# Square sums of two units through one constant stationary matrix in a spectral convolution

**Profiler page.** How to read it: one execution, slowest core, us unless ns; L and a number is a source line. 1 busy time by engine, 2 the same in 40 slices (tenths; PEclk the granted TensorE clock), 3 DMA queues, 4 the chain that set the end, 5 groups by cost and what they waited for, 6 DMA issues and landing times.

```text
span 2894.2 us, 90920 instructions
## 1 busy us (share of the span) xinstructions
PE 2329.6 (80%) x39936; PEld 2225.8 (77%) x39936; DVE 1600.4 (55%) x2310; ACT 1107.1 (38%) x1169; POOL 306.6 (11%) x1241
## 2 busy tenths in 40 slices
PE   7999999999999934545554454456999999999999
PEld 7999999999999934444444444456998888988988
DVE  5555555555555423534444444445776766766767
ACT  2444444444444424343334333332332323322323
POOL 2323323232332200000000000000000000000000
PEclk9999999999999966656576666657999999999999
DMA  7666777666677698989999998989999999999998
GB/s 196 194 201 191 210 223 209 194 193 191 194 225 218 169 218 282 319 284 318 298 289 292 322 290 287 306 270 342 358 367 378 370 369 375 385 361 365 372 374 310
DMA packets 385278, 818.14 MB, mean 283 GB/s; under 512 B 9744, under 2 KB 140816, under 8 KB 370576
## 3 DMA queue, kind: packets, MB, share of 16 engines
q1 hardware_dynamic: 318608, 741.81, 76.4%
q10 hardware_dynamic: 66272, 70.29, 8.9%
HBM read 541.53 MB, written 270.53 MB: 281 GB/s over the span
## 4 chain that ended last, share of the span: by engine, by line
PE 76%; issue 11%; DMA 9%; ACT 1%; SPq 1%; ACTq 1%; DVE 1%; POOL 0%; DVEq 0%; POOLq 0%
PE ps L961 17%; PE ps L869 16%; PE ps L882 16%; PE ps L973 13%; PE ps L936 12%; DMA wring<-L_conv_weights_imag_dram 7%; PE ps L896 1%; PE ps L898 1%; DMA f_spectrum<-arena 1%; ACTq L770 1%; DMA g_spectrum<-arena 1%; ACT arena L802 1%; PE ps L897 1%; DMA arena<-f_spectrum 0%; DMA wring<-in_x_dram 0%
## 5 line engine op out<-in xcount | busy, mean ns | idle before, releaser
L936 PE MATMUL ps<-arena,wring 128*32 128x64 f32 x16640 | 448.8, 296 | 476.4 <-issue 364.9
L936 PEld LDWEIGHTS ps<-arena,wring 128*32 128x32 f32 x16640 | 417.5, 168 | 507.6 <-issue 499.4
L961 PE MATMUL ps<-tab,arena 128*64 128x128 f32 x8192 | 515.3, 280 | 47.0 <-issue 33.7
L869 PE MATMUL ps<-tab,wring 128*128 128x128 f32 x4096 | 538.9, 277 | 13.8 <-ACT arena L735 11.8
L746 ACT ACTIVATE arena<-ps,stat 128x390 f32<-128x390 f32 (+1 forms) x384 | 342.6, 893 | 490.4 <-PE ps L882 490.4
L848 ACT ACTIVATE arena<-ps,small 128x1024 f16<-128x1024 f32 x256 | 285.2, 1114 | 629.7 <-PE ps L961 629.7
L882 PE MATMUL ps<-tab,arena 128*128 128x130 f32 x4096 | 522.1, 275 | 0.2 <-DVE arena L575 0.2
L961 PEld LDWEIGHTS ps<-tab,arena 128*64 128x64 f32 x8192 | 453.1, 139 | 74.0 <-issue 48.3
L869 PEld LDWEIGHTS ps<-tab,wring 128*128 128x128 f32 x4096 | 496.2, 193 | 14.1 <-issue 14.1
L690 DVE SCALAR_TENSOR_TENSOR arena<-ps,small,arena 128x1024 f16<-128x1024 f32 x256 | 328.6, 1284 | 293.1 <-ACT arena L848 293.1
L882 PEld LDWEIGHTS ps<-tab,arena 128*128 128x128 f32 x4096 | 489.7, 191 | 0.5 <-ACT arena L735 0.4
(11 more groups left out here) (34 smaller groups left out, 464.5 us busy)
## 6 DMA issues: line engine op xcount, KB each, us to landing
wring<-in_x_dram SPq DMA_DIRECT2D x128, 1024.0 KB, 14.6
out_dram<-wring SPq DMA_DIRECT2D x63, 2048.0 KB, 17.1
wring<-L_conv_weights_real_dram SPq DMA_DIRECT2D x32, 2080.0 KB, 18.2
wring<-L_conv_weights_imag_dram ACTq DMA_DIRECT2D x32, 2080.0 KB, 22.1
g_spectrum<-arena SPq DMA_DIRECT2D x32, 2080.0 KB, 22.3
arena<-g_spectrum SPq DMA_DIRECT2D x128, 520.0 KB, 11.5
f_spectrum<-arena SPq DMA_DIRECT2D x30, 2080.0 KB, 13.5
arena<-f_spectrum SPq DMA_DIRECT2D x15, 4160.0 KB, 27.2
```

The lines of the kernel that those rows point to most:

```text
L869: ins = nc.tensor.matmul(ps_t[n][:, c * P:c * P + P], x1[j % XR][:, 4 * n + c], dft_h, start=True, stop=True)
L936: ins = nc.tensor.matmul(ps_g[(m * GPQ + n) % 4][OH * k:OH * k + OH, y - n * GK], w_sb[:, m % 2, :, k * KY + y], planes[:, s::2 - s, k, :, ...
L961: ins = nc.tensor.matmul(ps_v[n % 2][KH * r:KH * r + KH, b, :, o], g3[:, s, o, n * CB + b, r:r + KH], table.rearrange("p (h m) -> p h m", ...
```

**Old kernel.**

- median of 3 runs: 2899.74 us (2896.87 to 2903.57)
- profiled execution, time: 2896.14 us
- profiled execution, span: 2894.2 us
- TensorE matmul busy: 2329.6 us (80%)
- VectorE busy: 1600.4 us (55%)
- ScalarE busy: 1107.1 us (38%)
- GpSimd busy: 306.6 us (11%)
- mean granted TensorE clock: 0.872

**Computes.**

```python
def _gn(v, G=32, eps=1e-5):
    g = v.reshape(B_, G, C_ // G, H_, W_)
    m = jnp.mean(g, axis=(2, 3, 4), keepdims=True)
    s = jnp.var(g, axis=(2, 3, 4), keepdims=True)
    return ((g - m) / jnp.sqrt(s + eps)).reshape(v.shape)

x_freq = jnp.fft.rfft2(x, norm='ortho')              # x is (32, 64, 128, 128) f32
x_seg = x_freq[:, :, :64, :].reshape(B, 64, 4, 16, 65)
out_top = jnp.einsum('bihxy,hioxy->bohxy', x_seg, w)  # w: (4, 64, 64, 16, 65) complex
x_out = jnp.fft.irfft2(pad(out_top), s=(128, 128), norm='ortho')
return x + (x_out + bias)                            # the conv is applied to _gn(x)
```

**Change tried.** A group's variance needs the sum over its rows of M2 (the `bn_stats` second moments) and of the squared difference of the even and odd means. Before, both are spread by GpSimd to 128 columns (16 copies per group) and are the stationary operands of matmuls with a one-column moving operand, two for each unit. After, GpSimd combines them into one value per row, unit and group (16 columns for both units); one matmul with a constant 128x128 stationary matrix sums it over the rows, so that every partition holds all 16 sums. VectorE multiplies them by a mask that is 1 for the partition's own group, and reduces over the groups. EPS is added by GpSimd in `variance` instead of by VectorE. VectorE waits for the tables ahead of its first step, since the mask is among them.

```diff
-            ROWS_STEPS = 2
+            ROWS_STEPS = 4
 # GpSimd, row_sums
                 tt(row_diff, me, mo, ALU.subtract).then_inc(rows_step, 1)
+                tt(row_m2, m2e, m2o, ALU.add)
                 tt(row_sum, spread(me), spread(mo), ALU.add)
-                tt(row_m2, spread(m2e), spread(m2o), ALU.add)
                 pool.wait_ge(rows_step, q * ROWS_STEPS + 1)
-                tt(row_dd, spread(row_diff), spread(row_diff), ALU.mult).then_inc(rows_step, 1)
+                tt(row_q, row_diff, row_diff, ALU.mult).then_inc(rows_step, 1)
+                pool.wait_ge(rows_step, q * ROWS_STEPS + 2)
+                tt(row_diff, row_q, row_const, ALU.mult).then_inc(rows_step, 1)
+                pool.wait_ge(rows_step, q * ROWS_STEPS + 3)
+                tt(row_q, row_m2, row_diff, ALU.add).then_inc(rows_step, 1)
 # GpSimd, variance
-                tt(tc, ta, consts[:, PER_16], ALU.mult).then_inc(var_step, 1)
+                tt(tc, ta, consts[:, PER_16], ALU.mult)
+                tt(d2, inner, consts[:, EPSILON], ALU.add).then_inc(var_step, 1)
...
-                tt(var, ta, inner, ALU.add).then_inc(var_step, 1)
+                tt(var, ta, d2, ALU.add).then_inc(var_step, 1)
 # VectorE, column_stats
-                nc.vector.tensor_scalar(inner, ps_q, EPS, None, ALU.add).then_inc(s_read, 1)
+                nc.vector.tensor_tensor(inner_of, ps_q, own_group.unsqueeze(1).to_broadcast([P, 2, 8]), ALU.mult)\
+                    .then_inc(q_read, 1)
+                dve.wait_ge(q_read, q + 1)
+                nc.vector.tensor_reduce(inner, inner_of, mybir.AxisListType.X, ALU.add).then_inc(s_read, 1)
 # VectorE, ahead of its first step
+            dve.wait_ge(tab_loaded, 16)
             steps_of(dve, step)
 # TensorE, turn_rows
                 for e in range(2):
-                    nc.tensor.matmul(ps_s[:, e], spread(row_sum[:, e]), ident, start=True, stop=True)
-                    nc.tensor.matmul(ps_q[:, e:e + 1], spread(row_m2[:, e]), ones_col, start=True, stop=False)
-                    ins = nc.tensor.matmul(ps_q[:, e:e + 1], spread(row_dd[:, e]), diff_col, start=False, stop=True)
+                    nc.tensor.matmul(ps_s[:, e], row_sum[:, e].rearrange("p g n -> p (g n)"), ident,
+                                     start=True, stop=True)
+                ins = nc.tensor.matmul(ps_q.rearrange("p e g -> p (e g)"), ones,
+                                       row_q.rearrange("p e g -> p (e g)"), start=True, stop=True)
                 ins.then_inc(s_done, 1)
```

More of the change, by code:

```diff
@@ L92, in spectral_conv_kernel @@
         views = []
-        for n in (P, NC, NC, P, P, P, P, 1, 1, 2):
+        for n in (P, NC, NC, P, P, P, P, P, 8, 2):
             views.append(tab[:, at:at + n])
             at += n
-        dft_h, dft_wr, dft_wi, ident, inv_r, inv_i, inv_w, ones_col, diff_col, dc_mask = views
+        dft_h, dft_wr, dft_wi, ident, inv_r, inv_i, inv_w, ones, own_group, dc_mask = views
         wring = ctx.enter_context(nc.sbuf_tensor("wring", [P, 2 * OH * WK * KY], fp32))
@@ L128, in spectral_conv_kernel @@
         t_sb = arena[:, 3 * PLANE:3 * PLANE + TR * XU].rearrange("p (s n m) -> p s n m", s=TR, m=P)
-        stat = ctx.enter_context(nc.sbuf_tensor("stat", [P, 1080], fp32))
+        stat = ctx.enter_context(nc.sbuf_tensor("stat", [P, 620], fp32))
         at = 0
         cols = []
-        for n in (2 * 2 * 8 * 6, 16, 256, 256, 256, 12, 2, 2, 2, 2, 2, 2, 2, 2, 2, 2, 16, 16, 8):
+        for n in (2 * 2 * 8 * 6, 16, 256, 16, 16, 12, 16, 2, 2, 2, 2, 2, 2, 2, 2, 2, 16, 16, 32, 2):
             cols.append(stat[:, at:at + n])
@@ L137, in spectral_conv_kernel @@
         st = cols[0].rearrange("p (s e g v) -> p s e g v", s=2, e=2, g=8)
-        row_diff = cols[1].rearrange("p (e g) -> p e g", e=2)
-        row_sum, row_m2, row_dd = (t.rearrange("p (e g n) -> p e g n", e=2, g=8) for t in cols[2:5])
+        row_sum = cols[2].rearrange("p (e g n) -> p e g n", e=2, g=8)
+        row_diff, row_m2, row_q = (cols[n].rearrange("p (e g) -> p e g", e=2) for n in (1, 3, 4))
+        inner_of = cols[6].rearrange("p (e g) -> p e g", e=2)
         sp_st = cols[5].rearrange("p (e v) -> p e v", e=2)
-        inner, var, sd, rs0, ms, d2, f2, ta, tb, tc = cols[6:16]
+        var, sd, rs0, ms, d2, f2, ta, tb, tc = cols[7:16]
         rstd, dc = cols[16:18]
-        consts = cols[18].rearrange("p (n m) -> p n m", n=4)
+        consts = cols[18][:, 0:10].rearrange("p (n m) -> p n m", n=5)
+        row_const = cols[18][:, 16:32].rearrange("p (e g) -> p e g", e=2)
+        inner = cols[19]
         used = 0
@@ L158, in spectral_conv_kernel @@
         ps_s = ps[:, 7, 0:2 * P].rearrange("p (e h) -> p e h", e=2)
-        ps_q = ps[:, 7, 2 * P:2 * P + 2]
+        ps_q = ps[:, 7, 2 * P:2 * P + 16].rearrange("p (e g) -> p e g", e=2)
         ps_g = [ps[:, 2 * s:2 * s + 2, :].rearrange("p a (y n) -> p (a y) n", n=2 * B) for s in range(4)]
@@ L174, in spectral_conv_kernel @@
         s_read = sem("s_read")
+        q_read = sem("q_read")
         var_step = sem("var_step")
@@ L222, in spectral_conv_kernel @@
         PAIRS = UNITS // 2
-        ROWS_STEPS, VAR_STEPS, ROOT_STEPS, RSTD_STEP = 2, 5, 7, 5
+        ROWS_STEPS, VAR_STEPS, ROOT_STEPS, RSTD_STEP = 4, 5, 7, 5
         def unit(i, j):
@@ L444, in _ @@
         def _(pool):
[L445 to L448, removed]
+            PER_512, PER_16, HALF, THREE_HALVES, EPSILON = range(5)
+            for n, value in enumerate((1.0 / 512, 1.0 / 16, -0.5, 1.5, EPS)):
+                nc.gpsimd.memset(consts[:, n], value)
+            nc.gpsimd.memset(row_const[:, :, :], float(W // 2)).then_inc(consts_ready, 1)
             pool.wait_ge(consts_ready, 1)
@@ L890, in turn_rows @@
                 wait(pe, s_read, q)
-                def spread(t):
-                    return t.rearrange("p g n -> p (g n)")
                 for e in range(2):
-                    nc.tensor.matmul(ps_s[:, e], spread(row_sum[:, e]), ident, start=True, stop=True)
-                    nc.tensor.matmul(ps_q[:, e:e + 1], spread(row_m2[:, e]), ones_col, start=True, stop=False)
-                    ins = nc.tensor.matmul(ps_q[:, e:e + 1], spread(row_dd[:, e]), diff_col, start=False, stop=True)
+                    nc.tensor.matmul(ps_s[:, e], row_sum[:, e].rearrange("p g n -> p (g n)"), ident,
+                                     start=True, stop=True)
+                ins = nc.tensor.matmul(ps_q.rearrange("p e g -> p (e g)"), ones,
+                                       row_q.rearrange("p e g -> p (e g)"), start=True, stop=True)
                 ins.then_inc(s_done, 1)
@@ L1006, in dft_tables @@
     ident = np.eye(n)
-    inner = np.full((n, 1), 1.0 / (2 * n * n))
+    ones = np.full((n, n), 1.0 / (2 * n * n))
+    own = np.where(p // 16 == np.arange(8)[None, :], 1.0, 0.0)
     mask = np.repeat(np.where(p % 8 == 0, -n / 4.0, 0.0), 2, 1)
@@ L1020, in dft_tables @@
     return np.ascontiguousarray(np.concatenate(
-        [dft_h, dft_wr, dft_wi, ident, inv_r, inv_i, inv_w, inner, inner * (n // 2), mask], 1), np.float32)
+        [dft_h, dft_wr, dft_wi, ident, inv_r, inv_i, inv_w, ones, own, mask], 1), np.float32)
 _INS = ["x", "L0_conv_weights_real", "L0_conv_weights_imag", "L0_conv_bias"]
```

**Predicted.** The prediction took TensorE to bound the forward stage, where the change acts. From 2899.7 us it took 43 us for the turns and added 1 us for VectorE's wait: about 2858 us, range 2848 to 2874.

**After the run.** The kernel now needs 1.2% less time.

The kernel after the change takes 2865.9 us (median of 4 runs, 2859.64 to 2866.27); the kernel before, in 4 runs beside it, 2899.16 us. The ratio is 0.988 (95% interval 0.9865 to 0.9895): 33 us, 1.2%, faster. The forecast was 2858 us.

The account below looks back on a forecast made before the run.

Parts of the forecast that it names:

- TensorE is the bound of the forward stage: Forward stage, first 1,010 us or so: TensorE busy almost without a gap, so work taken from its queue shortens the stage directly.
- Six pairs at 0.112 us, 0.67 us a turn, 43 us in all: Statistics turn: 12 load-matmul pairs (1.34 us) become six, about 0.67 us; 64 turns save 43 us.
- GpSimd and VectorE stay off the path: Statistics: GpSimd about even, VectorE perhaps 0.3 us more, covered by some 3 us of slack on either side.
- The feared case: Statistics: longer GpSimd and VectorE chain makes TensorE wait some 1.0 us a turn, about 2920 us; slower by over 0.2%: 0.03.
- x loads that arrive too late: Forward stage: x loads closer to their limit could take back part of the gain; no size given.
- VectorE's wait for the tables, 1 us added to the sum: Kernel start: VectorE's new wait may cost a microsecond or two; 1 us entered in the sum.
- The later stages shift earlier unchanged: Stages behind the forward stage: they start earlier but last as long as before; no term in the sum.

**Why the prediction was right in direction and size, and where it failed.**

The change made the kernel 33 us faster (2899.16 to 2865.9 us). The main cause: each of the 64 turns of the statistics takes six load-matmul pairs out of TensorE's queue, and TensorE bounds the forward stage. Beside that, two effects in untouched code partly cancelled one another, -18 us in the mix stage and +32 us in the inverse stage. Neither was foreseen; together they cost 14 us, more than the 8 us by which the forecast of 2858 us was off. That the total came within the forecast's range of 2848 to 2874 us is in part luck: with the loss and without the gain the kernel would have taken about 2884 us.

**TensorE is the bound of the forward stage: right.** It is busy without a gap from 200 to 400 and from 600 to 800 us on either side of the change (200.00 of 200 us), and the stage got shorter by 41.5 us. Between 40 and 950 us of the changed kernel it waits for no other engine and no transfer; two pauses for which the profile shows no cause take 2.9 us (one of 1.9 before).

**Six pairs at 0.112 us, 0.67 us a turn, 43 us in all: right.** A turn went from 1.34 to 0.67 us, and the period of two units from 15.66 to 14.98 us. That one-column moving operands cost as much as 128-column ones was the reading that carried it: in the kernel before, loads of a 128x128 matrix follow each other at 0.11 us whichever operand moves, so what counts is how many matrices are loaded. In TensorE's timeline there, the two pairs with 128 moving columns (L896) take 0.22 us to the next load, and so do the two with one column (L897):

```profile
416.60 0.30 PEld L896 LDWEIGHTS ps<-tab,stat 128*128 128x128 f32 x2
416.71 0.39 PE L896 MATMUL ps<-tab,stat 128*128 128x128 f32 x2
416.82 0.30 PEld L897 LDWEIGHTS ps<-tab,stat 128*128 128x128 f32 x2
416.93 0.28 PE L897 MATMUL ps<-tab,stat 128*128 128x1 f32 x2
417.04 0.30 PEld L898 LDWEIGHTS ps<-tab,stat 128*128 128x128 f32 x2
```

With three spare matmuls put back into each turn of the changed kernel, of 16 moving columns each, the turn took 1.34 us again and the forward stage 1045.5 us, against 1044.6 before the change. So the forward gain hangs on the count.

**GpSimd and VectorE stay off the path: right.** GpSimd got five more short operations a turn and not four (the addition of EPS in the variance was left out of the count), yet its operations around the turn take 3.64 us in place of 3.68. The two VectorE operations take 0.16 and 0.17 us. The feared case, that their longer chain would hold TensorE some 1.0 us in each turn, did not come, nor did x loads that arrive too late: from 40 to 950 us TensorE waited for neither, though the DMA share was 0.70 to 0.73 in the stretches where it had been 0.66 to 0.69.

**VectorE's wait for the tables, 1 us added to the sum: wrong, but small.** VectorE's first `bn_stats` starts at 8.77 us in place of 7.38, but the second, held by its transfer, at 12.38 in place of 12.45, so the delay was gone before TensorE's first statistics (17.16 against 17.42 us).

**"The later stages shift earlier unchanged": this step failed.** 48 of the 64 turns stand in TensorE's instruction list, the rest repeat a loop; so the change removed 144 matmuls, 576 instructions, ahead of the later loops, which is 64 modulo 256. In the mix stage the trace shows that TensorE comes in pieces of about 256 instructions (126 to 128 matmul records and as many loads) with a pause of about 3 us between them. The DMA queue of instructions moves packets of 16.4 KB, and one of them falls into the pause that ends at 1305.91 us (1303.39 to 1304.51). So each repeat of a loop begins with what is left of such a piece behind the loop's start. For the inverse loop that was enough before the change to hide the next packet, which came at 2208.18 us while TensorE was still at work: one pause of 5.2 to 6.5 us in each repeat. After it, 16 matmul records were left, and a second pause of 3.65 to 4.47 us followed, with a packet in it (2146.24 to 2147.35): 5.6 us more in each of 6 repeats, 34 us. In the whole stage the pauses grew from 33.7 to 60.2 us, and TensorE's busy time from 870.1 to 876.8 us as the mean granted clock fell from 0.98 to 0.96. The mix loop's first piece grew from 32 records to 64, and the pauses of that stage fell from 117 to 109.

That the place in the code is the cause, and not the buffers that moved when the table grew, was shown both ways. With 64 instructions of satisfied waits (for a semaphore that had long been reached) between the mix and inverse stages, in time in which TensorE is idle, the changed kernel's inverse stage fell from 938.3 to 908.8 us and the whole from 0.988 to 0.9762 of the kernel before. With 192 such instructions in the kernel before, its inverse loop came to the changed kernel's place, showed the same second pause, and the stage grew from 906.0 to 943.4 us. With 64 such instructions ahead of the mix stage instead, so that both loops of the changed kernel stood where they did before, the mix stage lost its gain (894.4 us), the inverse stage its loss (910.7 us), and the kernel came to 0.9843 of before. That is 46 us, close to the 43 us that the turns alone were forecast to give.

The Trainium skill describes such a fetch, on its page "Runtime: NRT & Kernel Launch", section "Instruction fetch mechanics": instructions are refilled in blocks of 256, read ahead only in sequence, and a taken branch to a block that isn't held has to wait for it. The trace agrees with the 256 and with the wait after a branch (5.2 to 6.9 us in the inverse loop here). The Trainium skill calls the crossing of a block there mostly hidden; that holds in the forward stage, but not in the mix stage, where 117 pauses took 364.1 of some 887 us.

Why the mix stage gains just 18 us is less closely shown than that the place decides it. A count of pieces gives 18 in each repeat before (4,210 instructions from a start 72 ahead of a boundary) and 17 after (136 ahead), one pause of some 3 us less in each of 6 repeats, 18 us. The trace bears that out only in part: the pauses without a cause in the profile fell by 8 and by 13.6 us, some 4 us of the gain lie in the part ahead of the loop's first repeat (207.1 to 203.3 us), and the instruction queue moves 18 packets in a repeat on both sides (1401.7 to 1517.6 us before, 1352.7 to 1463.9 after). No run varied the place in smaller steps, so this account stays open.

**What to carry to other kernels.**

Where TensorE is the bound and stationary operands are of full size, count the matrices loaded, not the columns moved (here 0.11 us a pair at 1, 16 and 128 moving columns): a constant stationary matrix that serves several results, at the price of some short operations on idle engines, is cheap. When a change adds or removes instructions in written-out code, the loops behind it move in the instruction list; look at the pauses behind each loop's repeat before putting a difference of 1% down to the change itself, and try a few satisfied waits in idle time, which here took another 34 us (1.2%) off the changed kernel.

**What the runs showed of the hardware that was not expected.**

- TensorE ran in the mix stage in pieces of 126 to 128 matmul records and as many loads with pauses of about 3 us between them: 117 pauses, 364.1 us, for which the profile names no other engine and no transfer. Of the 131 gaps of over 1 us in that stage, 120 hold the end of a 16.4 KB packet of the instruction queue (1303.39 to 1304.51 in the one that ends at 1305.91). TensorE works through a piece in 2.2 to 3.7 us there, faster than the next one comes; in the forward stage, where the same number of instructions takes some 14 us (128 matmul records at 0.112 us), the pauses are gone but for the loop's one repeat.
- A repeat of TensorE's loop cost a pause of 5.2 to 6.9 us in the inverse stage even in the better place, and a second one of 3.4 to 4.6 us when the loop's start left room for only 16 matmul records.
- After such a pause 32 matmul records took 3.68 us where 1.97 is usual; the granted clock of that stretch (2204.99 to 2208.67 us of the kernel before) was 0.50, the lower level of 1.2 GHz. The granted clock over the inverse stage was 0.98 with one pause in each repeat and 0.96 with two.
